# Attention on one NeuronCore: transposes of the probabilities ahead of the value products in every step

## Chip, cores and metric

One NeuronCore of a Trainium2 chip runs the whole program. The metric is the device time of one execution in microseconds; of several executions the median counts.

## What is computed

Four blocks work on x of 32 sequences x 32 tokens x 512 channels: a state-space convolution with a ternary feed-forward, grouped-query attention over a paged cache with eight experts behind it, and two low-rank blocks. The change lies in the attention alone. Cut to that:

```
q = rope(rmsnorm(x @ Wq.T)); k = rope(rmsnorm(x @ Wk.T)); v = x @ Wv.T   # 32 query heads, 8 key heads, D = 128
k_all = concat([k_cache[block_table], k])      # 512 cached keys + 32 new ones
v_all = concat([v_cache[block_table], v])
scores = einsum('bqhd,bkhd->bhqk', q, k_all) * SCALE      # 4 query heads share a key head
scores = where(valid, scores, -1e30)
probs = softmax(scores)
o = einsum('bhqk,bkhd->bqhd', probs, v_all)
```

## The kernel before

The attention phase works on 256 units: 32 sequences (B) times 8 key heads (HK). A unit has 128 query rows (4 query heads x 32 tokens) and 544 keys (512 of the cache, 32 new). Nothing schedules it: each engine's instruction stream is written out by hand, `unit_steps` (L1137) unrolls 16 steps (two sequences) for the start, puts 16 steps in a loop that runs 14 times, and unrolls 16 again for the end. Semaphores alone hold the engines together. Every engine goes through its steps in order, and a step n works on different units on different engines:

- **TensorE** (`step`, L1391): `score(n)` (L1351) makes the scores of unit n in two pieces of 256 and 288 keys with three passes each (L114 to L116), into PSUM tile a_sc, two buffers. `mix(n-4)` (L1376) multiplies the transposed probabilities of unit n-4 with the values: four blocks of 128 cached keys (L1388) and one of new keys (L1389) into a_oo. `turn(n-2)` (L1365) transposes the probabilities of unit n-2: four blocks of cached keys (L1374) into a_tpm, two buffers, and the 32 new keys (L1375) into a_tpn, whose two halves lie in one tile.
- **VectorE** (`step`, L1311): adds mask and takes the row's extreme from a_sc into a_sm (L1321, the negated scores); low parts of the keys of unit n+2 (L1303); in one step of eight it makes the next sequence's mask (L1297); then it waits for the exponentials of unit n, takes the reciprocal of their sum (L1330), and only behind that `move_new(n-2)` copies a_tpn into a_ptn (L1286); low parts of queries (L1309).
- **ScalarE** (`step`, L1250): waits for a_sm of unit n, exponential into a_pr with the sum (L1257); `move_out(n-4)` copies a_oo into a_ob (L1230); `move_main(n-2)` copies a_tpm into a_ptm (L1224); high parts of keys of unit n+3 (L1240) and of queries of unit n+4 (L1249).
- **GpSimd** (L1206): multiplies a_pr with the reciprocal into a_pn, which `turn` reads; it also issues the indirect loads of values (L1091). SyncE loads keys, queries and new values and stores outputs.

What `turn` and `mix` wait for, and what each lets go:

```
def turn(n, u):                      # L1365
    pe.wait_ge(normed, n + 1)
    if not early(n, 2): pe.wait_ge(moved_m, n - 1)
    if not early(n, 1): pe.wait_ge(moved_n, n)      # move_new of unit n - 1
...
def mix(n, u, s, h, i):              # L1376
    pe.wait_ge(moved_m, n + 1)
    pe.wait_ge(moved_n, n + 1)
    if not early(n, 1): pe.wait_ge(o_moved, n)      # move_out of unit n - 1
```

So the transposes of unit n-2 in step n wait for VectorE's copy of unit n-3, which VectorE makes in its step n-1, behind the reciprocal of unit n-1. The products of unit n-4 in step n wait for ScalarE's copy of the output of unit n-5, made in its step n-1, behind the exponential of unit n-1.

Of the kernel before, what the change touches and what calls it, by code (L numbers as in the profile page):

```python
# [31 lines left out]
HQ, HK = 32, 8  # L32
# [46 lines left out]
def early(n, k):  # L79

    return isinstance(n, int) and n < k
# [30 lines left out]
def three_passes(nc, out, w_hi, w_lo, x_hi, x_lo, start, stop):  # L112

    nc.tensor.matmul(out, w_hi, x_hi, start=start, stop=False)  # L114
    nc.tensor.matmul(out, w_hi, x_lo, start=False, stop=False)  # L115
    return nc.tensor.matmul(out, w_lo, x_hi, start=False, stop=stop)  # L116
# [978 lines left out]
def attention_phase(nc, d, g, cache):  # L1095
# [7 lines left out]
    with ExitStack() as ctx:  # L1103
# [25 lines left out]
        NU = B * HK  # L1129
        TURN = 2 * HK  # L1130
        PAGES_ALL = NPP + 1
        LOW_AHEAD, HIGH_AHEAD = 2, 3
        TURN_LAG, MIX_LAG = 2, 4
# [3 lines left out]
        def unit_steps(eng, step):  # L1137

            for u in range(TURN):
                step(u, u, 0)  # L1140
            with eng.Fori(1, B // 2 - 1) as i:
                for u in range(TURN):
                    step(i * TURN + u, u, i)
            last = B // 2 - 1
            for u in range(TURN):
                step(last * TURN + u, u, last)

        def pages(part, first, last):

            return part[:, first * PSIZE:last * PSIZE].rearrange("p (j k) -> p j k", k=PSIZE)  # L1150
# [5 lines left out]
        def exists(n, by):  # L1156
            return not isinstance(n, int) or n + by < NU

        def ahead(n, u, i, by):

            return (n + by, u + by, i) if u + by < TURN else (n + by, u + by - TURN, i + 1)

        with nc.Block() as block:
# [53 lines left out]
            @block.scalar  # L1217
            def _(act):
                def move_main(n, q):

                    act.wait_ge(turned, n + 1)
                    if not early(n, 4):
                        act.wait_ge(mixed, n - 3)
                    nc.scalar.activation(ptm[q][:], tpm[q % 2][:], ACT.Copy).then_inc(moved_m, 1)  # L1224

                def move_out(n, v, s, h):
                    act.wait_ge(mixed, n + 1)
                    if h == 0 and not early(n, 2 * HK):
                        act.wait_ge(stored[s], (n - s * HK))
                    nc.scalar.activation(ob[s][:, h, :], oo[:, v, :], ACT.Copy).then_inc(o_moved, 1)  # L1230

                def high_keys(n, u, i):

                    v, slot, h = u % RING, u // HK, u % HK
                    if h == 0:
                        act.wait_ge(k_in[slot], (i + 1) * (16 * NPP))
                        act.wait_ge(qk_in[slot], (i + 1) * 32)
                    if not early(n, RING):
                        act.wait_ge(scored, n - (RING - 1))
                    nc.scalar.activation(pages(kh[v], 0, PAGES_ALL), kb[slot][:, :, h, :], ACT.Copy).then_inc(high, 1)  # L1240

                def high_queries(n, s, h, i):

                    if h == 0:
                        act.wait_ge(qk_in[s], (i + 1) * 32)
                    if not early(n, TURN):
                        act.wait_ge(scored, n - (TURN - 1))
                    queries = slice(h * G, (h + 1) * G)
                    nc.scalar.activation(qh[s][:, queries], qk[s][:, queries], ACT.Copy).then_inc(q_high, 1)  # L1249

                def step(n, u, i):
                    s, h = u // HK, u % HK
                    act.wait_ge(shifted, n + 1)
                    if not early(n, 2):
                        act.wait_ge(normed, n - 1)
                    v = u % 2
                    nc.scalar.activation(pr[v][:], sm[v][:], ACT.Exp, bias=mx[:, v:v + 1], scale=-1.0,  # L1257
                                         accum_out=den[:, v:v + 1]).then_inc(exped, 1)
                    if not early(n, MIX_LAG):
                        w = (u - MIX_LAG) % TURN  # L1260
                        move_out(n - MIX_LAG, w % 2, w // HK, w % HK)
                    if not early(n, TURN_LAG):
                        move_main(n - TURN_LAG, (u - TURN_LAG) % 4)
                    if exists(n, HIGH_AHEAD):
                        high_keys(*ahead(n, u, i, HIGH_AHEAD))
                    if exists(n, Q_AHEAD):
                        m, w, j = ahead(n, u, i, Q_AHEAD)
                        high_queries(m, w // HK, w % HK, j)

                for n in range(Q_AHEAD):  # L1270
                    high_queries(n, 0, n, 0)
                for n in range(HIGH_AHEAD):
                    high_keys(n, n, 0)
                unit_steps(act, step)
                for u in range(TURN - MIX_LAG, TURN):
                    move_out(NU - TURN + u, u % 2, 1, u % HK)
                    if u < TURN - MIX_LAG + TURN_LAG:
                        move_main(NU - TURN + u + (MIX_LAG - TURN_LAG), (u + MIX_LAG - TURN_LAG) % 4)

            @block.vector  # L1280
            def _(dve):
# [70 lines left out]
            @block.tensor  # L1352
            def _(pe):
                def score(n, u, s, h, i):
                    v, r = u % 2, u % RING
                    pe.wait_ge(low, n + 1)
                    pe.wait_ge(q_low, n + 1)
                    if not early(n, 2):
                        pe.wait_ge(shifted, n - 1)
                    queries = slice(h * G, (h + 1) * G)  # L1360
                    for keys in (slice(0, HALF - FRONT), slice(HALF - FRONT, KEYS)):
                        last = three_passes(nc, sc[v][:, FRONT + keys.start:FRONT + keys.stop], qh[s][:, queries], ql[s][:, queries],
                                            kh[r][:, keys], kl[r][:, keys], True, True)
                    last.then_inc(scored, 1)

                def turn(n, u):
                    v = u % 2
                    pe.wait_ge(normed, n + 1)
                    if not early(n, 2):
                        pe.wait_ge(moved_m, n - 1)  # L1370
                    if not early(n, 1):
                        pe.wait_ge(moved_n, n)
                    for j in range(VCH):
                        nc.tensor.transpose(tpm[v][:, j, :], pn[v][:, j * P:(j + 1) * P], g["ident"][:])  # L1374
                    nc.tensor.transpose(tpn[:, v, :], pn[v][:, CACHE:KEYS], g["ident"][:]).then_inc(turned, 1)  # L1375

                def mix(n, u, s, h, i):

                    v = u % 2
                    if h == 0:  # L1380
                        pe.wait_ge(v_in[s], (i + 1) * (16 * VCH))
                        pe.wait_ge(vn_in[s], (i + 1) * 16)
                    pe.wait_ge(moved_m, n + 1)
                    pe.wait_ge(moved_n, n + 1)
                    if not early(n, 1):
                        pe.wait_ge(o_moved, n)
                    for j in range(VCH):
                        nc.tensor.matmul(oo[:, v, :], vb[s][:, j, h * D:(h + 1) * D], ptm[u % 4][:, j, :], start=j == 0, stop=False)  # L1388
                    nc.tensor.matmul(oo[:, v, :], vn[s][:, h * D:(h + 1) * D], ptn[u % 4][:], start=False, stop=True).then_inc(mixed, 1)  # L1389

                def step(n, u, i):  # L1391
                    score(n, u, u // HK, u % HK, i)
                    if not early(n, MIX_LAG):
                        w = (u - MIX_LAG) % TURN
                        mix(n - MIX_LAG, w, w // HK, w % HK, i if u >= MIX_LAG else i - 1)
                    if not early(n, TURN_LAG):
                        turn(n - TURN_LAG, u % 2)

                unit_steps(pe, step)
                last = B // 2 - 1  # L1400
                for u in range(TURN - MIX_LAG, TURN):
                    mix(NU - TURN + u, u, 1, u % HK, last)
                    if u < TURN - MIX_LAG + TURN_LAG:
                        turn(NU - TURN + u + (MIX_LAG - TURN_LAG), u % 2)

# [534 lines left out]
def program(nc, d, out, upto=99):  # L1942
    Core.used.clear()
    with ExitStack() as ctx:
# [75 lines left out]
        if upto > 1:  # L2020
            cache = CacheLoads(nc, ca, d, g)
            project_phase(nc, d, g, cache)
            attention_phase(nc, d, g, cache)
# [125 lines left out]
```

## Time and profile before

| | |
|---|---|
| median of 3 runs | 1806.52 us (1806.27 to 1807.14) |
| the profiled execution, its own time | 1805.77 us |
| its span | 1804.1 us |
| TensorE matmul busy | 1606.6 us, 89% of the span |
| TensorE weight load busy | 1405.9 us, 78% |
| VectorE / ScalarE / GpSimd busy | 1158.9 / 872.3 / 681.7 us |
| attention phase on TensorE | 627.7 us to about 1259 us |

In the rows, PE is TensorE's matmuls, PEld its weight loads, DVE VectorE, ACT ScalarE, POOL GpSimd. A row of the timeline gives the start in us from the span's start, the duration in us, the engine, the line, the operation, what it writes and reads, and for an instruction before which its engine sat idle, how long and who released it. Matmuls overlap each other and their weight loads; of a row of several (x8) the duration is from the first's start to the last's end.

### The profile page before, as it was taken

The numbers are of one execution on the slowest core, as the hardware profiler recorded it, in microseconds if no ns is written. First come the engines' busy times: TensorE is split into PE (matmuls) and PEld (weight loads), VectorE is DVE, ScalarE is ACT, GpSimd is POOL, SyncE is SP. The second block draws the span as 40 slices with busy tenths as digits, with TensorE's granted clock in tenths as the row PEclk, the third lists the DMA queues.
The fourth block names the chain that finished last, engine by engine and source line by source line (L and its number), as shares of the span: only waits on it lengthen the run. The fifth ranks groups of instructions, "written<-read, shape, count | busy, mean of one in ns | idle before, by whom it ended". The sixth has DMA issues, their size and how long they took to land. (4 is left out here: it accounts for less than half of the span.)

```text
span 1804.1 us, 34346 instructions
## 1 busy us (share of the span) xinstructions
PE 1606.6 (89%) x9858; PEld 1405.9 (78%) x9858; DVE 1158.9 (64%) x2953; ACT 872.3 (48%) x2028; POOL 681.7 (38%) x682
## 2 busy tenths in 40 slices
PE   0789995999999799999999999999799974769988
PEld 0768774888888699999999999998688843547767
DVE  7344443899997188888888888876345533743673
ACT  1012201554554299999999999987011122621110
POOL 1022213555665145555555555553322215630000
PEclk9999997999999899999999999999899987979999
DMA  3611064434434378888888888884444456920212
GB/s 111 211 47 47 23 194 153 133 111 128 128 118 134 139 244 276 280 294 276 274 296 284 272 290 292 267 272 144 140 141 140 138 217 237 339 88 2 69 53 92
DMA packets 222210, 320.04 MB, mean 177 GB/s; under 512 B 20707, under 2 KB 164739, under 8 KB 219844
## 3 DMA queue, kind: packets, MB, share of 16 engines
q1 hardware_dynamic: 201236, 244.02, 41.2%
q0 software_dynamic: 20912, 75.25, 12.4%
q8 instruction: 32, 0.52, 0.1%
q14 instruction: 30, 0.25, 0.0%
HBM read 265.11 MB, written 54.08 MB: 177 GB/s over the span
## 5 line engine op out<-in xcount | busy, mean ns | idle before, releaser
L1206 POOL TENSOR_SCALAR a_pn<-a_pr,a_rc 128x544 f32<-128x544 f32 x256 | 197.6, 772 | 275.1 <-DVE a_rc L1330 271.2
L1388 PE MATMUL a_oo<-a_ptm,a_vb 128*128 128x128 f32 x2048 | 271.2, 275 | 3.9 <-DMA a_vb<-in_v_rows,a_vidx 1.8
L1388 PEld LDWEIGHTS a_oo<-a_ptm,a_vb 128*128 128x128 f32 x2048 | 253.0, 191 | 8.1 <-issue 6.0
L1321 DVE CUSTOM_DVE_ANT_0 a_sm<-a_sc,a_mask 128x544 f32<-128x544 f32 x256 | 185.4, 724 | 51.3 <-PE a_sc L116 44.9
L1257 ACT ACTIVATE a_pr<-a_sm,a_mx 128x544 f32<-128x544 f32 x256 | 192.1, 751 | 53.3 <-DVE a_mx L1321 50.8
L1303 DVE TENSOR_TENSOR a_kl<-a_kb,a_kh 128x544 fp32r<-128x544 f32 x256 | 186.1, 727 | 0.4 <-ACT a_kh L1240 0.4
L114 PE MATMUL a_sc<-a_kh,xh 128*128 128x256 f32 (+1 forms) x512 | 169.3, 331 | 10.1 <-DVE a_kl L1303 10.1
L114 PE MATMUL q_acc<-q_wh,xh 128*128 128x512 f32 x384 | 159.5, 415 | 9.7 <-POOL q_wl L895 9.3
L1240 ACT ACTIVATE a_kh<-a_kb 128x544 fp32r<-128x544 f32 x256 | 166.8, 652 | 0.0
L1374 PE MATMUL a_tpm<-ident_sb,a_pn 128*128 128x128 f32 x1024 | 153.7, 273 | 1.9 <-DVE a_ptn L1286 1.5
L116 PE MATMUL q_acc<-q_wh,xl 128*128 128x512 f32 x384 | 153.2, 399 | 0.0
L115 PE MATMUL q_acc<-q_wl,xh 128*128 128x512 f32 x384 | 152.5, 397 | 0.0
L1224 ACT ACTIVATE a_ptm<-a_tpm 128x512 f32<-128x512 f32 x256 | 150.5, 588 | 0.9 <-PE a_tpn L1375 0.8
L115 PE MATMUL a_sc<-a_kl,xh 128*128 128x256 f32 (+1 forms) x512 | 148.1, 289 | 0.0
L116 PE MATMUL a_sc<-a_kh,xh 128*128 128x256 f32 (+1 forms) x512 | 147.9, 289 | 0.0
L905 POOL TENSOR_TENSOR q_qr<-q_qc,q_qs 128x512 f32<-128x512 f32 x80 | 103.1, 1288 | 107.8 <-PE q_tp L1042 77.1
L1091 POOL DMA_INDIRECT a_vb<-in_v_rows,a_vidx x128 | 133.2, 1040 | 25.8 <-issue 24.0
L1374 PEld LDWEIGHTS a_tpm<-ident_sb,a_pn 128*128 128x128 f32 x1024 | 120.4, 142 | 2.3 <-issue 1.7
L114 PE MATMUL wo_acc<-slots_hi,wo_mh 128*128 128x512 f32 x256 | 102.6, 401 | 14.5 <-DVE wo_ml L1433 14.5
L114 PEld LDWEIGHTS a_sc<-a_kh,xh 128*128 128x128 f32 x512 | 97.7, 191 | 14.0 <-DVE a_kl L1303 10.8
L472 POOL TENSOR_TENSOR slots_lo<-slots_raw,slots_hi 128x512 fp32r<-128x512 f32 x32 | 50.6, 1582 | 143.2 <-ACT slots_hi L468 143.2
L116 PE MATMUL wo_acc<-slots_hi,wo_ml 128*128 128x512 f32 x256 | 102.4, 400 | 0.0
(293 smaller groups left out, 3787.7 us busy)
## 6 DMA issues: line engine op xcount, KB each, us to landing
a_kb<-in_kT_pages SPq DMA_DIRECT2D x512, 128.0 KB, 4.5
qk_scr<-q_st SPq DMA_DIRECT2D x80, 256.0 KB, 2.3
gu_raw<-in_w_gu SPq DMA_DIRECT2D x33, 512.0 KB, 3.8
a_qk<-qk_scr SPq DMA_DIRECT2D x32, 512.0 KB, 5.9
o_scr<-a_ob SPq DMA_DIRECT2D x32, 512.0 KB, 4.3
wo_o<-o_scr SPq DMA_DIRECT2D x8, 2048.0 KB, 8.5
e_raw<-in_w_e SPq DMA_DIRECT2D x30, 512.0 KB, 5.8
q_raw<-in_w_qkv SPq DMA_DIRECT2D x12, 1024.0 KB, 5.3
```

The costliest lines, as they stand in the source:

```text
L114: nc.tensor.matmul(out, w_hi, x_hi, start=start, stop=False)
L115: nc.tensor.matmul(out, w_hi, x_lo, start=False, stop=False)
L116: return nc.tensor.matmul(out, w_lo, x_hi, start=False, stop=stop)
L1091: self.nc.gpsimd.indirect_dma_start(self.values[s][:, j, :], None, self.d["v_rows"], bass.IndirectOffsetOnAxis(ap=self.rows[s][:, j:j + 1] ...
L1206: nc.gpsimd.tensor_scalar(pn[v][:], pr[v][:], rc[:, v:v + 1], 1.0, ALU.mult, ALU.mult).then_inc(normed, 1)
L1224: nc.scalar.activation(ptm[q][:], tpm[q % 2][:], ACT.Copy).then_inc(moved_m, 1)
L1240: nc.scalar.activation(pages(kh[v], 0, PAGES_ALL), kb[slot][:, :, h, :], ACT.Copy).then_inc(high, 1)
L1257: nc.scalar.activation(pr[v][:], sm[v][:], ACT.Exp, bias=mx[:, v:v + 1], scale=-1.0, accum_out=den[:, v:v + 1]).then_inc(exped, 1)
L1303: nc.vector.tensor_tensor(pages(kl[v], 0, PAGES_ALL), kb[slot][:, :, h, :], f32(pages(kh[v], 0, PAGES_ALL)), ALU.subtract).then_inc(low, 1)
L1321: nc.vector.tensor_tensor_reduce(out=sm[v][:], in0=sc[v][:, SCORES], in1=mask[s][:], scale=-ATT_SCALE, scalar=3e38, op0=ALU.add, op1=ALU.m ...
L1374: nc.tensor.transpose(tpm[v][:, j, :], pn[v][:, j * P:(j + 1) * P], g["ident"][:])
L1388: nc.tensor.matmul(oo[:, v, :], vb[s][:, j, h * D:(h + 1) * D], ptm[u % 4][:, j, :], start=j == 0, stop=False)
```

## The change

Inside each step, TensorE issues `turn(n-2)` ahead of `mix(n-4)`, and ScalarE `move_main(n-2)` ahead of `move_out(n-4)`. The last steps behind the loop are swapped in the same way. No instruction, wait or buffer is added or removed; VectorE, GpSimd and SyncE keep their streams.

```diff
@@ ScalarE, step
+                    if not early(n, TURN_LAG):
+                        move_main(n - TURN_LAG, (u - TURN_LAG) % 4)
                     if not early(n, MIX_LAG):
                         w = (u - MIX_LAG) % TURN
                         move_out(n - MIX_LAG, w % 2, w // HK, w % HK)
-                    if not early(n, TURN_LAG):
-                        move_main(n - TURN_LAG, (u - TURN_LAG) % 4)
@@ ScalarE, the end
-                    move_out(NU - TURN + u, u % 2, 1, u % HK)
                     if u < TURN - MIX_LAG + TURN_LAG:
                         move_main(NU - TURN + u + (MIX_LAG - TURN_LAG), (u + MIX_LAG - TURN_LAG) % 4)
+                    move_out(NU - TURN + u, u % 2, 1, u % HK)
@@ TensorE, step
                     score(n, u, u // HK, u % HK, i)
+                    if not early(n, TURN_LAG):
+                        turn(n - TURN_LAG, u % 2)
                     if not early(n, MIX_LAG):
                         w = (u - MIX_LAG) % TURN
                         mix(n - MIX_LAG, w, w // HK, w % HK, i if u >= MIX_LAG else i - 1)
-                    if not early(n, TURN_LAG):
-                        turn(n - TURN_LAG, u % 2)
@@ TensorE, the end
-                    mix(NU - TURN + u, u, 1, u % HK, last)
                     if u < TURN - MIX_LAG + TURN_LAG:
                         turn(NU - TURN + u + (MIX_LAG - TURN_LAG), u % 2)
+                    mix(NU - TURN + u, u, 1, u % HK, last)
```

On TensorE, from the scores of one step to those of the next (a_sc1 is a unit's scores, a_pn1 the probabilities of the unit two before it, a_ptm1 the transposed ones of the unit four before it; the names in brackets are the semaphores waited for), before:

```order
L114 MATMUL a_sc1<-a_kh1,xh 128x256 [waits att_shifted,att_q_low,att_low]
L115 MATMUL a_sc1<-a_kl1,xh 128x256
L116 MATMUL a_sc1<-a_kh1,xh 128x256
L114 MATMUL a_sc1<-a_kh1,xh 128x288
L115 MATMUL a_sc1<-a_kl1,xh 128x288
L116 MATMUL a_sc1<-a_kh1,xh 128x288
L1388 MATMUL a_oo<-a_ptm1,a_vb0 128x128 [waits att_o_moved,att_moved_n,att_moved_m]
L1388 MATMUL a_oo<-a_ptm1,a_vb0 128x128 x3
L1389 MATMUL a_oo<-a_ptn1,a_vn0 128x128
L1374 MATMUL a_tpm1<-ident_sb,a_pn1 128x128 [waits att_moved_n,att_moved_m,att_normed]
L1374 MATMUL a_tpm1<-ident_sb,a_pn1 128x128 x3
L1375 MATMUL a_tpn<-ident_sb,a_pn1 32x128
```

and the same step on TensorE in the changed kernel:

```order
L116 MATMUL a_sc1<-a_kh1,xh 128x288
L1374 MATMUL a_tpm1<-ident_sb,a_pn1 128x128 [waits att_moved_n,att_moved_m,att_normed]
L1374 MATMUL a_tpm1<-ident_sb,a_pn1 128x128 x3
L1375 MATMUL a_tpn<-ident_sb,a_pn1 32x128
L1388 MATMUL a_oo<-a_ptm1,a_vb0 128x128 [waits att_o_moved,att_moved_n,att_moved_m]
L1388 MATMUL a_oo<-a_ptm1,a_vb0 128x128 x3
L1389 MATMUL a_oo<-a_ptn1,a_vn0 128x128
L114 MATMUL a_sc0<-a_kh2,xh 128x256 [waits att_shifted,att_q_low,att_low]
```

The transposes, with their three waits, now stand directly behind the scores, and the products behind them. On ScalarE, from one exponential to the next, before:

```order
L1257 ACTIVATE a_pr0,a_den<-a_sm0,a_mx 128x544 [waits att_normed,att_shifted]
L1230 ACTIVATE a_ob0<-a_oo 128x128 [waits att_mixed]
L1224 ACTIVATE a_ptm2<-a_tpm0 128x512 [waits att_turned]
L1240 ACTIVATE a_kh3<-a_kb0 128x544 [waits att_scored]
L1249 ACTIVATE xh<-a_qk1 128x128 [waits att_qk_in1]
```

and the same stretch of ScalarE in the changed kernel:

```order
L1257 ACTIVATE a_pr0,a_den<-a_sm0,a_mx 128x544 [waits att_normed,att_shifted]
L1224 ACTIVATE a_ptm2<-a_tpm0 128x512 [waits att_turned]
L1230 ACTIVATE a_ob0<-a_oo 128x128 [waits att_mixed]
L1240 ACTIVATE a_kh3<-a_kb0 128x544 [waits att_scored]
L1249 ACTIVATE xh<-a_qk1 128x128 [waits att_qk_in1]
```

The copy of the output a_ob has moved behind the copy of the transposed probabilities a_ptm.

## Rows read from the trace of the kernel before

**Rows 1.** Busy time in stretches; columns engine busy (x count), PEclk, DMA share, GB/s:
```profile
622.00:640.00 18.00, 9.96 (x64) 8.88 (x65) 12.37 (x36) 12.66 (x31) 8.52 (x12) 0.76 0.96 318
705.50:744.50 39.00, 38.90 (x338) 38.51 (x337) 32.06 (x101) 35.82 (x97) 20.91 (x26) 1.00 0.87 284
1172.80:1245.00 72.20, 70.31 (x610) 69.52 (x609) 57.75 (x180) 64.80 (x174) 37.48 (x45) 1.00 0.76 251
```
**Rows 2.** Waits, 640 to 1245 us; engine, line, released by, us, times, longest:
```profile
DVE a_rc L1330 <- ACT a_pr L1257: 58.0, 217, 0.4
DVE a_sm L1321 <- PE a_sc L116: 42.4, 177, 0.5
...
PEld a_oo L1388 <- issue: 4.1, 15, 0.3
...
PEld a_oo L1388 <- DMA a_vb<-in_v_rows,a_vidx: 2.1, 1, 2.1
```
**Rows 3.** Timeline, one step of TensorE's weight loads, 907.05 to 909.47 us:
```profile
907.05 0.19 PEld L114 LDWEIGHTS a_sc<-a_kh,xh 128*128 128x128 f32 x1
...
907.78 0.99 PEld L1388 LDWEIGHTS a_oo<-a_ptm,a_vb 128*128 128x128 f32 x8
...
908.92 0.47 PEld L1374 LDWEIGHTS a_tpm<-ident_sb,a_pn 128*128 128x128 f32 x4
...
909.47 0.19 PEld L114 LDWEIGHTS a_sc<-a_kh,xh 128*128 128x128 f32 x1
```
**Rows 4.** Timeline of the same stretch, VectorE and ScalarE:
```profile
907.40 0.26 ACT L1230 ACTIVATE a_ob<-a_oo 128x128 f32<-128x128 f32 x1
...
907.56 0.59 ACT L1224 ACTIVATE a_ptm<-a_tpm 128x512 f32<-128x512 f32 x1
907.62 0.28 DVE L1286 COPY a_ptn<-a_tpn 32x128 f32<-32x128 f32 x1
...
908.30 0.72 DVE L1321 CUSTOM_DVE_ANT_0 a_sm<-a_sc,a_mask 128x544 f32<-128x544 f32 x1 [0.20 <-PE a_sc L116]
...
909.07 0.75 ACT L1257 ACTIVATE a_pr<-a_sm,a_mx 128x544 f32<-128x544 f32 x1 [0.19 <-DVE a_mx L1321]
...
909.95 0.16 DVE L1330 RECIPROCAL a_rc<-a_den 128x1 f32<-128x1 f32 x1 [0.27 <-ACT a_pr L1257]
...
910.04 0.28 DVE L1286 COPY a_ptn<-a_tpn 32x128 f32<-32x128 f32 x1
```
**Rows 5.** Timeline, third step of the phase, when there are no products yet:
```profile
635.27 0.26 DVE L1286 COPY a_ptn<-a_tpn 32x128 f32<-32x128 f32 x1
...
635.64 0.42 PEld L1374 LDWEIGHTS a_tpm<-ident_sb,a_pn 128*128 128x128 f32 x4 [1.68 <-issue]
...
635.67 0.63 PE L1374 MATMUL a_tpm<-ident_sb,a_pn 128*128 128x128 f32 x4 [1.48 <-DVE a_ptn L1286]
...
636.14 0.19 PEld L114 LDWEIGHTS a_sc<-a_kh,xh 128*128 128x128 f32 x1
```
**Rows 6.** Timeline, the first step of a loop round:
```profile
900.24 0.99 PEld L1388 LDWEIGHTS a_oo<-a_ptm,a_vb 128*128 128x128 f32 x8
...
901.01 0.73 DVE L1321 CUSTOM_DVE_ANT_0 a_sm<-a_sc,a_mask 128x544 f32<-128x544 f32 x1 [0.47 <-PE a_sc L116]
...
901.86 0.75 ACT L1257 ACTIVATE a_pr<-a_sm,a_mx 128x544 f32<-128x544 f32 x1 [0.51 <-DVE a_mx L1321]
...
902.60 0.26 ACT L1230 ACTIVATE a_ob<-a_oo 128x128 f32<-128x128 f32 x1
...
902.97 0.97 PEld L1388 LDWEIGHTS a_oo<-a_ptm,a_vb 128*128 128x128 f32 x8 [0.27 <-issue]
```
**Rows 7.** Timeline, a step with the mask:
```profile
912.62 0.99 PEld L1388 LDWEIGHTS a_oo<-a_ptm,a_vb 128*128 128x128 f32 x8
...
914.42 0.57 DVE L1297 TENSOR_SCALAR a_mask<-keyidx_sb,a_length 128x544 f32<-128x544 f32 x1
...
914.99 0.26 DVE L1286 COPY a_ptn<-a_tpn 32x128 f32<-32x128 f32 x1
```
**Rows 8.** Timeline, the last transposes and the last two groups of products:
```profile
1255.37 0.47 PEld L1374 LDWEIGHTS a_tpm<-ident_sb,a_pn 128*128 128x128 f32 x4
...
1256.07 0.97 PEld L1388 LDWEIGHTS a_oo<-a_ptm,a_vb 128*128 128x128 f32 x8 [0.16 <-issue]
```

## The prediction

> **What bounds the kernel now.** I read the busy time by stretches first, to see where the change acts. In the attention, one round of 16 steps (705.5 to 744.5 us) shows weight loads on TensorE for 38.51 of 39.00 us, at a granted clock of 1.00 (2.4 GHz) [rows 1]; VectorE has 32.06, ScalarE 35.82. So TensorE has next to no idle time, and 256 steps of some 2.43 us make the phase. The list of waits then says what the little idle time is: TensorE waits before the value products 15 times, 4.1 us in all, and once 2.1 us for a load of values [rows 2]. VectorE and ScalarE wait far more (58.0 us for the exponential, 42.4 us for scores), which costs nothing as long as TensorE is fed. Last I read the timeline of one step, because a full engine can be just about to wait. TensorE's weight loads start at 907.05 (scores), 907.78 (products), 908.92 (transposes) and 909.47 (next scores) [rows 3]: scores take 0.73 us, products 1.14, transposes 0.55, together 2.42.
>
> How near are the waits? Taking 0 at 907.78, the instant at which the engine leaves the scores, the chain behind these scores is [rows 4]: masked scores start at 0.52 (908.30), the exponential at 1.29 (909.07), the reciprocal at 2.17 (909.95), the copy a_ptn at 2.26, ending at 2.54 (910.32). The transposes of the next step wait for this copy. Before, they come at 2.42 + 1.14 = 3.56, 1.02 us behind the copy's end. The products wait for the output copy a_ob, which starts as the exponential ends and ends 0.24 us before 907.90, at 907.66, and the products start at 907.78, 0.12 later. That wait has no room at all, and it is the one that shows: at the first step of each loop round VectorE starts the masked scores 0.77 after the products instead of 0.52, the a_ob copy ends at 902.86, and the products start only at 902.97 [rows 6].
>
> **The change, part by part.** No work is added, so TensorE's 2.42 us per step stay. What moves is the deadline of each wait.
>
> 1. Output copy to products. A release from ScalarE costs TensorE 0.11 us (902.86 to 902.97 [rows 6]), so of the 0.12 us above 0.01 is room. ScalarE now makes the a_ptm copy (0.59 us) first, so the a_ob copy ends up to 0.59 later, and the products stand 0.55 later: short by up to 0.03 us, which any delay of the transposes ahead of the products covers. ScalarE's copies themselves wait for nothing new: the transposes now end earlier, and the products of a step end about 1.14 + 0.55 + 0.3 = 2.0 us after the scores are left, while ScalarE reaches the a_ob copy only behind the exponential (1.29 + 0.75 = 2.04) and the a_ptm copy. Cost: nothing; the stall of item 2 hides it, and without that stall it is rival C.
>
> 2. New-key copy to transposes. The transposes now want to start at 2.42 after the previous step's zero. The copy ends at 2.54. What a release costs on TensorE stands in the one place where transposes follow scores at once, at the start of the phase, while there are no products: copy ends at 635.53, weight load starts at 635.64, so 0.11 us, and the profile names the copy as the releaser [rows 5]. So L = 2.54 + 0.11 = 2.65 is needed and 2.42 is there: short by 0.23 us, in every step. The Trainium skill (Advanced Engine Details and Errata, Network/Comms) puts the reading of a semaphore by a sequencer at 50 to 100 ns; with its low end L would be 2.59 and the sum below 0.06 / 2 x 256, some 8 us, less. The trace shows a little more than the upper end, and for this very wait, so its 0.11 stands [rows 5].
>
>  What a shortage of 0.23 costs per step is not 0.23. Call T(k) the start of the transposes in step k. Scores of step k+1 are left at T(k) + 2.42. The copy that T(k+2) waits for follows from those scores, so T(k+2) is at least T(k) + 2.42 + 2.65 = T(k) + 5.07: two steps share one shortage. After a stall TensorE catches up a little: from stalled transposes to the next scores it took 0.50 us (635.64 to 636.14 [rows 5]) against 0.55 (908.92 to 909.47 [rows 3]). So two steps take 5.07 - 0.05 = 5.02, one step 2.51, which is 0.09 more than 2.42. Over 256 steps: 0.09 x 256 = 23 us. This is the term on which all hangs.
>
> 3. The mask. In 32 steps VectorE makes a mask (0.57 us) ahead of the reciprocal; the copy then ends at 915.25, 2.63 after 912.62 [rows 7], 0.09 later than usual. The 1.02 us hid this; now it costs between half (two steps share it) and all: 32 x 0.045 to 32 x 0.09, 1.4 to 2.9 us. I take 2.
>
> 4. The round's first step. Its delay, (901.01 - 900.24) - 0.52 = 0.25 at the masked scores and 0.08 more at the exponential (0.85 behind them against 0.77) [rows 4, 6], costs TensorE 0.27 us each now, 4.1 us in all [rows 2]. It is in the new chain just as well, 0.33 against 0.27, shared or not: 0.17 to 0.33. Net between -2 and +1 us; I take 0.
>
> 5. The end. Behind the last transposes before stand two groups of products (the first at 1256.07 [rows 8]); now three. One more group is 1.14 us, part of it under the copies that the last group waits for: 0 to 1.1, I take 1.
>
> 6. SyncE and GpSimd keep their streams. GpSimd's normalising waits for transposes of two units before, which now end earlier. The load of values that once held the products up (2.1 us [rows 2]) does so as before. A stall of this size leaves the clock alone: the stretch from 1172.8 to 1245 us has that gap in it and a granted clock of 1.00 [rows 1], while 0.76 shows only where TensorE was busy for 9.96 of 18 us.
>
> Sum: 23 + 2 + 0 + 1 = 26 us on the profiled execution's 1805.77, 1831.8; the median of the runs lies 0.75 above that execution, so the forecast is 1832.5 us. Bounds: were the release only half as dear as in [rows 5, 6] (0.05), L would be 2.59, a step (2.42 + 2.59 - 0.05) / 2 = 2.48, and the sum 15.4 + 1.4 - 2 + 0 = 15; without any catching up, 2.535 a step, and with the small terms at their upper ends, it is 29.4 + 2.9 + 1 + 1.1 = 34.
>
> **The rivals.**
>
> A. The engine is full, so order does not matter: 1806.5 us. For it: weight loads fill 98.7% of a round [rows 1], and the change leaves their number alone. The Trainium skill says so too (Perfetto Trace Analysis, Identifying the Most-Contended Engine): the engine with the highest occupancy, TensorE judged by its weight loads, is the one to optimise. Against it: full only means that the waits were just met. The deadline of the transposes moves by 1.14 us, and 1.02 less the release, 0.91, was the room. Chance 0.05.
>
> B. Faster. The only wait that held TensorE up in the rounds is the one for a_ob before the products, 4.1 us [rows 2]. If the copy a_ptn comes in time (the chain from scores to copy would have to be 0.23 us shorter than in the rows, for instance because ScalarE and VectorE are less in each other's way when TensorE's transposes fall elsewhere), the round's delays fall into the room of 0.55 us that the products got, and 4.1 us go: 1806.5 - 4.1 = 1802.4, more if the plain 2.42 is itself held by that wait (0.01 x 256 = 2.6, 1799.8). For it: the products sit exactly on that wait in every step, which looks like more than chance. It decides if L is at most 2.42. Against it: copy and transposes stand with their release in the very order of the change in [rows 5]. Chance 0.08.
>
> C. The a_ob copy takes over. If the transposes are in time but the products are not: a_ob ends at 2.04 + 0.59 + 0.26 = 2.89, released at 3.00, wanted at 2.42 + 0.55 = 2.97, 0.03 us in each of 256 steps, 7.7 us: 1814. Chance 0.04.
>
> D. Every step pays the whole shortage: 0.23 x 256 = 59 us, 1865. It would need the scores to be held back by the same copy in the same step, or a further wait on VectorE that grows with it. Against it: nothing in the scores' waits moves, and masked scores wait for the scores only. Chance 0.03.
>
> That the change does not do what it says is not open: both streams show the swap.
>
> **How the numbers follow.** My forecast has 0.80. The range 1814 to 1843 takes in C, both bounds of the sum (1821.5 and 1841) and a little for stalls that add up otherwise; A, B and D are left out (0.16) and a few in a hundred of my own case. A measurement of this kernel can tell about 0.2% (3.6 us) from no change. Slower by more: my case, C and D, 0.87; within: A, 0.05; faster: B, 0.08.
>
> **What would show each step.** In the profile after, the timeline of a step should have TensorE's weight loads at scores, transposes, products; transposes 0.11 us behind the end of a copy a_ptn, with a gap of 0.1 to 0.2 us before them in every step or in every other one, and rounds of 16 steps in about 40.5 us against 38.95. The waits should list transposes waiting for DVE a_ptn some 200 times or more, 20 to 30 us in all, and no longer products 15 times. The clock stays 1.00. I am wrong if the transposes start without a gap (A, B), if the gap stands before the products (C), or if steps take 2.6 us or more (D).

## The result, and the profile after

The changed kernel takes 1825.95 us (median of 6, 1823.96 to 1828.38) against 1806.83 us before: ratio 1.0108, 95% interval 1.0097 to 1.0119, 19.1 us slower. The forecast was 1832.5 us, slower, range 1814 to 1843. Its profiled execution took 1828.38 us, 22.6 more than the profiled one before (1805.77); 19.3 of these lie in the attention, and the rest lies in phases whose code is the same in both.

The timeline of two steps of the changed kernel, TensorE's weight loads with the copies of VectorE and ScalarE between them:

```profile
926.44 0.28 DVE L1286 COPY a_ptn<-a_tpn 32x128 f32<-32x128 f32 x1
...
926.60 0.19 PEld L116 LDWEIGHTS a_sc<-a_kh,xh 128*128 128x128 f32 x1
...
926.71 0.27 ACT L1230 ACTIVATE a_ob<-a_oo 128x128 f32<-128x128 f32 x1
...
926.83 0.42 PEld L1374 LDWEIGHTS a_tpm<-ident_sb,a_pn 128*128 128x128 f32 x4
...
927.33 0.97 PEld L1388 LDWEIGHTS a_oo<-a_ptm,a_vb 128*128 128x128 f32 x8
...
928.96 0.28 DVE L1286 COPY a_ptn<-a_tpn 32x128 f32<-32x128 f32 x1
...
929.04 0.19 PEld L116 LDWEIGHTS a_sc<-a_kh,xh 128*128 128x128 f32 x1
...
929.35 0.42 PEld L1374 LDWEIGHTS a_tpm<-ident_sb,a_pn 128*128 128x128 f32 x4
...
934.31 0.42 PEld L1374 LDWEIGHTS a_tpm<-ident_sb,a_pn 128*128 128x128 f32 x4
...
939.29 0.42 PEld L1374 LDWEIGHTS a_tpm<-ident_sb,a_pn 128*128 128x128 f32 x4
```

These answer to [rows 3, 4]. The copy a_ptn ends at 926.72 and 929.24, and each time the transposes start 0.11 us later, 926.83 and 929.35. This step is 2.52 us instead of 2.42. Others are shorter, and they alternate: two ordinary steps together take 4.98 us (934.31 to 939.29), 2.49 each. The last weight load of the scores starts at 929.04; a group follows such a load at 0.13 when nothing holds it (907.65 to 907.78 before), so the gap is 0.18 us here and 0.10 in the step before. Products start at once behind the transposes, though the a_ob copy (926.98) comes only 0.35 us ahead of them. Over the whole phase 220 of the 256 groups of transposes start late and 0.11 or 0.12 us behind the end of an a_ptn copy. The first group of each round is late as well, but only 0.04 to 0.06 us behind the copy. Most of the other 22 have no gap before them.

The first transposes of two successive rounds, each behind the round's slow first step:

```profile
911.87 0.42 PEld L1374 LDWEIGHTS a_tpm<-ident_sb,a_pn 128*128 128x128 f32 x4 [0.42 <-issue]
...
952.10 0.31 PEld L1374 LDWEIGHTS a_tpm<-ident_sb,a_pn 128*128 128x128 f32 x3 [0.42 <-issue]
```

A round is 40.23 us; before, from products at 902.97 [rows 6] to the same place in the next round, 941.91, it was 38.94. The difference is 1.29 us per 16 steps, 20.6 us over 256. In the waits from 640 to 1265 us (columns as in [rows 2]):

```profile
ACT a_pr L1257 <- DVE a_mx L1321: 70.6, 231, 0.7
DVE a_sm L1321 <- PE a_sc L116: 69.7, 227, 0.7
DVE a_rc L1330 <- ACT a_pr L1257: 59.0, 215, 0.4
...
PEld a_tpm L1374 <- issue: 13.4, 56, 0.6
PE a_tpm L1374 <- ACT a_ptm L1224: 3.3, 14, 0.4
...
PEld a_tpm L1374 <- POOL a_pn L1206: 0.5, 2, 0.3
```

VectorE waits 69.7 us for scores instead of 42.4, ScalarE 70.6 us for VectorE's masked scores instead of 46.7: starved engines behind a TensorE that is stalled by a chain through both. The wait before the products is gone. The stall that now sets the time is listed under "issue", 56 times, because most of these gaps are too small for a bracket (926.83 and 929.35 have none). Where the list does name a releaser, a_ptm, the timeline of that step says otherwise:

```profile
911.26 0.58 ACT L1224 ACTIVATE a_ptm<-a_tpm 128x512 f32<-128x512 f32 x1
...
911.48 0.28 DVE L1286 COPY a_ptn<-a_tpn 32x128 f32<-32x128 f32 x1
...
911.90 0.63 PE L1374 MATMUL a_tpm<-ident_sb,a_pn 128*128 128x128 f32 x4 [0.21 <-ACT a_ptm L1224]
```

Of the two copies a_ptm ends later, at 911.84. But `turn(n)` waits for `moved_m` n - 1 only, and this a_ptm copy is number n: the one that the transposes need was made a step earlier. The a_ptn copy ends at 911.76, 0.11 before 911.87.

### The profile page after: what moved, and what is told of

It is laid out like the page before. It is cut to its first block and busy times, and to the rows that moved or that the text cites. A ratio compares the mean times of both kernels' runs of the same rounds, so it can differ in the third digit from the quotient of the medians.

```text
span 1826.7 us, 34332 instructions
## 1 busy us (share of the span) xinstructions
PE 1625.8 (89%) x9858; PEld 1404.6 (77%) x9858; DVE 1155.5 (63%) x2953; ACT 870.9 (48%) x2028; POOL 680.1 (37%) x682
## 5 line engine op out<-in xcount | busy, mean ns | idle before, releaser
L1388 PEld LDWEIGHTS a_oo<-a_ptm,a_vb 128*128 128x128 f32 x2048 | 248.8, 192 | 4.5 <-issue 1.4
L1374 PE MATMUL a_tpm<-ident_sb,a_pn 128*128 128x128 f32 x1024 | 160.0, 279 | 5.9 <-ACT a_ptm L1224 4.6
L1374 PEld LDWEIGHTS a_tpm<-ident_sb,a_pn 128*128 128x128 f32 x1024 | 109.3, 141 | 30.4 <-issue 16.3
L114 PEld LDWEIGHTS a_sc<-a_kh,xh 128*128 128x128 f32 x512 | 98.2, 192 | 11.2 <-DVE a_kl L1303 11.1
L115 PE MATMUL wo_acc<-slots_lo,wo_mh 128*128 128x512 f32 x256 | 102.6, 401 | 0.0
```

## The experiments

All change the order, or add instructions, in the attention only. Each ratio is against the kernel before, run on the same chip.

**1. The copy ahead of the exponential's wait.** VectorE of the changed kernel:

```diff
+                    if not early(n, TURN_LAG):
+                        move_new(n - TURN_LAG, (u - TURN_LAG) % 4)
                     dve.wait_ge(exped, n + 1)
                     if not early(n, 2):
                         dve.wait_ge(normed, n - 1)
                     nc.vector.reciprocal(rc[:, v:v + 1], den[:, v:v + 1]).then_inc(inverse, 1)
-                    if not early(n, TURN_LAG):
-                        move_new(n - TURN_LAG, (u - TURN_LAG) % 4)
```

> The changed kernel, with VectorE's copy a_ptn moved ahead of its wait for the exponential. Theory (the transposes wait for this copy, which stands behind the reciprocal): the copy then ends some 0.3 us before the exponential does, the transposes start without a gap, steps fall back to 2.42 us, and the time is 1800 to 1810 us, a gap being left at most at the first step of a round, before the products. Rival (the new order costs on TensorE itself, or through ScalarE's order of copies): the time stays at 1820 to 1828 us with steps of 2.5 us.

Measured 1808.17 us, ratio 1.001 (1.000 to 1.002). The copy's place behind the reciprocal is the cause: with the copy moved up, some 1 us of the 19 is left. A timeline of it; the copy ends at 950.00, 0.35 us before the transposes:

```profile
949.73 0.27 DVE L1286 COPY a_ptn<-a_tpn 32x128 f32<-32x128 f32 x1
...
950.09 0.16 DVE L1332 RECIPROCAL a_rc<-a_den 128x1 f32<-128x1 f32 x1
...
950.35 0.49 PEld L1374 LDWEIGHTS a_tpm<-ident_sb,a_pn 128*128 128x128 f32 x4
950.44 0.26 ACT L1230 ACTIVATE a_ob<-a_oo 128x128 f32<-128x128 f32 x1
...
950.91 0.97 PEld L1388 LDWEIGHTS a_oo<-a_ptm,a_vb 128*128 128x128 f32 x8
```

Here the transposes no longer stall while ScalarE keeps its new order, which is the case of rival C. The a_ob copy ends at 950.70 and the products start 0.21 us later, without a gap; a release takes 0.11. So the products have 0.1 us of room in an ordinary step. They wait only at the first step of a round, and the transposes only in the two steps with a mask: a round takes 39.06 us, against 38.94 before.

**2. Each half of the change alone.** `step` and the end of ScalarE as before with TensorE's new order, and the reverse:

```diff
@@ tensor_only against the changed kernel: ScalarE, step (the end likewise)
-                    if not early(n, TURN_LAG):
-                        move_main(n - TURN_LAG, (u - TURN_LAG) % 4)
                     if not early(n, MIX_LAG):
                         w = (u - MIX_LAG) % TURN
                         move_out(n - MIX_LAG, w % 2, w // HK, w % HK)
+                    if not early(n, TURN_LAG):
+                        move_main(n - TURN_LAG, (u - TURN_LAG) % 4)
@@ scalar_only against the changed kernel: TensorE, step (the end likewise)
-                    if not early(n, TURN_LAG):
-                        turn(n - TURN_LAG, u % 2)
                     if not early(n, MIX_LAG):
                         w = (u - MIX_LAG) % TURN
                         mix(n - MIX_LAG, w, w // HK, w % HK, i if u >= MIX_LAG else i - 1)
+                    if not early(n, TURN_LAG):
+                        turn(n - TURN_LAG, u % 2)
```

> Only TensorE's order is changed, ScalarE copies outputs first as before. Theory: the wait for VectorE's copy sets the step, ScalarE's order has no part in it, so 1823 to 1829 us, the same as the whole change, steps of 2.51 us. Rival (ScalarE's order has a share of the cost): under 1818 us. A third way: ScalarE, which now has to wait for the later products ahead of its other copies, falls behind: over 1832 us.

Measured 1825.61 us, ratio 1.0102 (1.0086 to 1.0117), rounds of 40.2 us: TensorE's order is the whole cost. ScalarE does wait for the products of its own step now (4.2 us, 15 times), and has room for it.

> Only ScalarE's order is changed, TensorE keeps products ahead of transposes. Theory: the products wait for the output copy, with 0.01 us of room and within one step; the copy comes 0.48 us later (start to start of the two copies), so nearly all of it is paid in every step: 0.47 x 252 = 118 us, about 1925 us, steps of 2.89 us, with the gap before the products. Rival (ScalarE's copies have room): 1803 to 1812 us.

Measured 1910.38 us, ratio 1.0571 (1.0552 to 1.059), 103 us: far from harmless, but 15 us short of the expectation. Its timeline shows which chain it is:

```profile
948.96 0.97 PEld L1388 LDWEIGHTS a_oo<-a_ptm,a_vb 128*128 128x128 f32 x8 [0.48 <-ACT a_ptm L1224]
...
950.61 0.27 PE L1375 MATMUL a_tpn<-ident_sb,a_pn 128*32 128x128 f32 x1
...
950.92 0.60 ACT L1224 ACTIVATE a_ptm<-a_tpm 128x512 f32<-128x512 f32 x1 [0.37 <-PE a_tpn L1375]
...
951.42 0.27 ACT L1230 ACTIVATE a_ob<-a_oo 128x128 f32<-128x128 f32 x1
...
951.80 0.97 PEld L1388 LDWEIGHTS a_oo<-a_ptm,a_vb 128*128 128x128 f32 x8 [0.40 <-ACT a_ptm L1224]
```

ScalarE's a_ptm copy now waits for the transposes of the same step, which stand last (to 950.88); a_ob follows at 951.42 and releases the next products at 951.80, 2.84 us after 948.96. (The bracket names a_ptm, which ended 0.17 us before a_ob; the products start 0.11 us behind a_ob.) That loop passes through one step only, products to products, and pays in full. I had the chain through the exponential, 2.89; once products are late, the scores they hang on were left earlier, so that chain shares its shortage over two steps. By the prediction's numbers that makes (2.42 + 3.00) / 2 = 2.71 us a step, an estimate, and this other one, 2.84, binds. The two halves of the change belong together in this sense: the ScalarE half is harmless only when TensorE transposes first.

**3. The size of the shortage.** Two spare reciprocals into a tile `a_spare` between reciprocal and copy, in both orders:

```diff
                     nc.vector.reciprocal(rc[:, v:v + 1], den[:, v:v + 1]).then_inc(inverse, 1)
+                    for w in range(2):
+                        nc.vector.reciprocal(spare[:, w:w + 1], den[:, v:v + 1])
```

> The changed kernel with two spare reciprocals of 128x1 on VectorE between the reciprocal and the copy a_ptn, each 0.09 to 0.13 us from start to start, so that the copy ends 0.18 to 0.26 us later. Theory (two steps share one shortage): half of it per step, 0.09 to 0.13, which is 23 to 33 us on top of 1826: 1849 to 1859 us. Rival (each step pays in full): 46 to 67 us on top, 1872 to 1893 us. Rival (the copy does not bind): 1826 us.

Measured 1839.47 us, ratio 1.0182 (1.0166 to 1.0197), 13 us over the change by the ratios. That is below the range expected, because the two delay the copy by less than expected:

```profile
950.49 0.16 DVE L1331 RECIPROCAL a_rc<-a_den 128x1 f32<-128x1 f32 x1 [0.27 <-ACT a_pr L1258]
950.57 0.20 DVE L1333 RECIPROCAL a_spare<-a_den 128x1 f32<-128x1 f32 x2
...
950.69 0.28 DVE L1287 COPY a_ptn<-a_tpn 32x128 f32<-32x128 f32 x1
```

and two successive steps of it:

```profile
933.40 0.42 PEld L1377 LDWEIGHTS a_tpm<-ident_sb,a_pn 128*128 128x128 f32 x4 [0.25 <-issue]
...
938.48 0.42 PEld L1377 LDWEIGHTS a_tpm<-ident_sb,a_pn 128*128 128x128 f32 x4 [0.26 <-issue]
```

The copy starts 0.20 us behind the reciprocal instead of 0.09 (910.04 - 909.95 [rows 4]), 0.11 later. Half of that over 256 steps is 14 us, all of it 28; 13 were measured, and the two intervals leave some 5 us on either side. The trace shows the sharing itself: two steps take 5.08 us where the changed kernel has 4.98, so both together pay the 0.1 us once.

> The kernel before with the same two spare reciprocals as delay_new, which delay the copy a_ptn by 0.12 us per step. Theory (room 0.9 us): 1804 to 1809 us. Rival (a later copy, or a busier VectorE, costs in any order): 13 us more, as in delay_new, 1820 us.

Measured 1807.02 us, ratio 1.0005 (0.9996 to 1.0015). The same delay is free in the old order.

> The changed kernel with VectorE's copy a_ptn directly ahead of the reciprocal, behind the same wait: the copy ends 0.08 us earlier and nothing else is easier. Theory (two steps share one shortage): 0.04 us per step, 10 us in all, 1814 to 1818 us. Rival (each step pays its own in full): 0.08 us per step, 20 us, 1805 to 1808 us. Rival (the copy has no part in it): 1826 us.

Its diff moves the two lines of `move_new` from behind the reciprocal to directly ahead of it. Measured 1822.57 us, ratio 1.0094 (1.0079 to 1.0108), so 2.5 us less than the change by the ratios, whose intervals overlap; in the profiles a round is 39.93 us against 40.23, 4.8 us over 16 rounds. The time excludes "each in full" and misses the range expected from "shared"; alone it could not be told from "no part". The rounds can: in the loop they take 39.91 to 39.95 us here and 40.21 to 40.25 in the change. The gain is half of what I expected. In ordinary steps the rule holds. Successive transposes of this kernel:

```profile
935.70 0.42 PEld L1374 LDWEIGHTS a_tpm<-ident_sb,a_pn 128*128 128x128 f32 x4
...
938.17 0.43 PEld L1374 LDWEIGHTS a_tpm<-ident_sb,a_pn 128*128 128x128 f32 x4
...
940.59 0.43 PEld L1374 LDWEIGHTS a_tpm<-ident_sb,a_pn 128*128 128x128 f32 x4
```

These two steps take 4.89 us, 2.445 each, where the change has 4.98, 2.49 each: 0.045 less, where half is 0.04 and all 0.08. What the expectation left out are other steps. In the mask's two steps of a round the copy did not come earlier, counted from the instant at which the scores are left: it ended at 2.66 and 2.59 us (medians), against 2.63 and 2.60 in the change. In the three steps behind the first of a round it did not either (2.52 to 2.54 in both kernels); why is open. With 2.55 for ordinary steps, those, and 0.33 for the first step put into the rule of the prediction's item 2 one step after another, a round comes to 40.0 us, and for the change to 40.4.

> The changed kernel with six spare reciprocals instead of two. Two delayed the copy by 0.12 us and cost 13 us of time; six should delay it by about 0.36 us. Theory (two steps share one shortage): 0.18 x 256 = 46 us on top of 1826, 1868 to 1876 us. Rival (each step in full): 92 us, about 1918 us.

Measured 2037.54 us, ratio 1.1292 (1.1274 to 1.131): 211 us over the change, outside both. The waits and the instruction queue of its profile:

```profile
DVE a_sm L1322 <- issue: 138.1, 14, 11.1
```

```profile
q14 instruction: 98, 0.80, 0.1%
```

At the start of each round of the loop but the first, 13 times, VectorE sat idle for 10.2 to 11.1 us before its first masked scores (the 14th wait of the line is one of 0.34 us at the first round). It was released by nothing but its own queue, and q14 moved 98 packets where every kernel with the shorter loop has 30. So this run measures something else, and the next one tests it:

> The kernel before with six spare reciprocals in every step of VectorE, as in delay_new6, which took 211 us more than the changed kernel. Theory: VectorE's loop of 16 steps has become too long for what its queue holds, and it loads instructions in every round (98 packets of the instruction queue against 30), about 11 us in each of 14 rounds, with the time that TensorE then runs at its lower clock: over 1950 us in the old order too, though there the copy has 0.9 us of room. Rival (the delay of the copy by 0.36 us did it): under 1812 us.

Measured 2000.49 us, ratio 1.1082 (1.106 to 1.1105), 97 packets, 14 waits of VectorE for issue, 144.2 us. Again 13 of them are long, 10.8 to 11.9 us, and one is 0.2. The order has little to do with it. Of the 195 us, 144 are these waits. The granted clock of 40 us windows with such a wait in them was 0.83 (705 to 745 us) and 0.88 (900 to 940), where the kernel before has 1.00, so part of each was spent at the lower of the two levels, 1.2 GHz, while or after TensorE stood still. That the rest of the 195 us comes from it is argued, not shown. For the question of halves the run of six says nothing.

**4. A version that keeps both rooms.** The copy first, and ScalarE's old order with TensorE's new one:

> TensorE's new order, ScalarE's old one (outputs first), and VectorE's copy a_ptn ahead of its wait for the exponential. Theory: both waits of TensorE now have room (the copy a_ptn ends before the exponential; the output copy ends 2.30 us after the scores are left, released at 2.41, and the products come at 2.97), so the 0.3 us at the first step of each round go too, 4 us in all: 1801 to 1805 us, no gap before products. Rival (ScalarE, which takes the output of the same step's products first, waits and falls behind): 1806 to 1815 us.

Measured 1806.68 us, ratio 1.000 (0.9988 to 1.0012). That lies above the range expected. The products' waits were gone from its list, so ScalarE does not fall behind, and still a round took 38.93 us. The missing 0.3 us sat in two steps of 16, the transposes 2.61 and 2.60 us apart: `move_new` stood behind `make_mask`.

> The kernel before with VectorE's copy a_ptn ahead of its wait for the exponential. There the copy had 0.9 us of room, so theory: no change, 1804 to 1809 us. If the copy ahead costs something by itself (it may have to wait for the transposes of its own step, which come last in this order and end 0.3 us after VectorE would want to copy), the reciprocal is late, and with it only GpSimd: up to 1812 us.

Measured 1804.01 us, ratio 0.9992 (0.9981 to 1.0003): no difference that can be told. So the copy's place matters only in the new order.

> As copy_first_tensor_only (TensorE's new order, ScalarE's old one), but VectorE's copy a_ptn also stands ahead of the mask, directly behind the low keys. In copy_first_tensor_only the only long steps left were two in a round, 2.54 and 2.61 us, where the mask delays the copy. Theory: they go, a round of 16 takes 38.65 us against 38.93, 4.5 us in all, so 1801 to 1804 us. Rival (the long steps are TensorE's own): 1805 to 1808 us.

```diff
                     if exists(n, LOW_AHEAD):
                         low_keys(*ahead(n, u, i, LOW_AHEAD))
+                    if not early(n, TURN_LAG):
+                        move_new(n - TURN_LAG, (u - TURN_LAG) % 4)
                     if next_batch and h == 5:
                         make_mask(i * 2 + (s + 1), 1 - s)
```

Measured 1802.55 us, ratio 0.9981 (0.9969 to 0.9993). One round of its transposes:

```profile
902.12 0.49 PEld L1374 LDWEIGHTS a_tpm<-ident_sb,a_pn 128*128 128x128 f32 x4
...
940.79 0.49 PEld L1374 LDWEIGHTS a_tpm<-ident_sb,a_pn 128*128 128x128 f32 x4
```

38.67 us, 2.417 per step, no gap in it: TensorE's own time, and the floor of a round with this work.

> As copy_before_mask, with TensorE's order behind the loop (the last four steps without scores) as in the kernel before. There the new order ends 6.0 us after the last transposes against 4.2. Theory: 1.8 us less than copy_before_mask, 1799 to 1803 us. Rival (the last transposes start later by as much): no difference.

Measured 1800.46 us, ratio 0.9973 (0.9962 to 0.9983). The attention from the first scores to the last a_ob copy took 626.9 us in its profile against 627.0 without the old end, so the end is worth 0.1 us and the rival was right: transposes that stand earlier in a step also stand further from its end. The 2 us between the two medians are no more than the intervals allow for. Both beat the kernel before, by 3 to 5 us.

## Why the prediction was right, and where it was not

- **What bounds.** Right: a full TensorE whose waits are just met. That the order on a full engine does not matter (rival A) was wrong here: weight loads filled 98.7% of a round and the swap cost 19 us. The Trainium skill (Perfetto Trace Analysis, Identifying the Most-Contended Engine) says which engine to optimise first, and TensorE was that engine; that its order is then free was the rival's own step.
- **Item 2, the new-key copy.** Right in place, chain and sharing. The release is 0.11 or 0.12 us in row after row; the 50 to 100 ns of the Trainium skill (Advanced Engine Details and Errata, Network/Comms) are slightly low for it. With their low end the forecast would have been 1825, nearer to the result, but for a reason that these rows contradict; only the first step of a round shows some 0.05. That copy is the cause is shown by copy_first_new; that each 0.1 us of it costs about half per step by delay_new. The size was 4 us too high, and this is the largest term that was mis-sized: 23 forecast, some 19 measured (2.49 against a free step of 2.417, over 256 steps). In the changed kernel the copy ends 2.52 us after the scores are left, not 2.54. And TensorE catches up by 0.07 us behind a stall, not 0.05: from stalled transposes to the instant at which the next scores are left it takes 2.34 us (median), from unstalled ones 2.41. (2.417 + 2.63 - 0.07) / 2 is 2.49.
- **Rival B.** Its condition, a copy that comes in time, was met in copy_before_mask, with ScalarE's old order: 1802.55 us, where rival B had 1802.4.
- **Item 1 and rival C.** Right that ScalarE's swap costs nothing under the stall (tensor_only is as slow). The a_ob copy did not hold the products inside the loop. Rival C's own sum, a shortage of 0.03 us without the stall, was wrong: copy_first_new has 0.1 us of room there. The sum put the whole a_ptm copy, 0.59 us, ahead of the a_ob copy, which starts 0.48 behind the start of the other.
- **Items 3 and 4, mask and first step.** The round as a whole grew by 1.29 us, which is 20.6 in all where items 2, 3 and 4 together had 25. With 19 for item 2 some 2 us are left for the mask and the first step together, as forecast (2 + 0). The two steps at a round's start take 5.18 us (2.83 and 2.35) against 4.98 elsewhere, so the first step costs 0.20 us a round where it cost 0.29 before. The remaining 0.2 us a round, 3 us in all, lie in the four steps behind it and in those with a mask. In copy_first_tensor_only the mask alone did cost, about 0.13 us each time, because there the other steps had room.
- **Item 5, the end.** Priced at 1 us; the pair of runs with old and new end shows 0.1.
- **Item 6.** Wrong in one part: "the load of values that once held the products up does so as before". It did not: the 2.1 us wait for a_vb [rows 2] is not in the profile after. In both profiles, and in that of copy_before_mask, GpSimd stands idle once for 2.6 to 2.7 us ahead of one load of values near the end of the loop. Before, the products then wait 2.1 us for a_vb. In the two others the transposes wait instead, for a_pn from GpSimd: 0.3 and 0.2 us in the change, 1.1 in copy_before_mask. What makes GpSimd stand there, and what sets the price, is open.
- **Sum.** In the profiles the attention phase went from 631.9 us (627.68 to 1259.59) to 651.2 (627.33 to 1278.52), 19.3 more: 20.6 of rounds, 2.1 less for the load, 0.8 at the start, at the end and in the waits for a_pn. Forecast 26. Of the 7 us between them, 4 are the size of item 2, and 2.1 the load of item 6.
- **What would show it.** The order of the weight loads, the gaps of 0.1 to 0.2 us, the clock (1.00 from 700 to 1260 us) and the round (40.5 forecast, 40.23 measured) came as written. The list of waits did not: it was to show transposes waiting for a_ptn some 200 times and 20 to 30 us; it shows 13.4 us under "issue" in 56 waits, though the timeline has the 220 late groups. The list counts idle time from the end of the weight load before (929.23 for the transposes at 929.35), and the 0.12 us that are left of a gap of 0.18 are too small to be in it.

## What to carry to other kernels

Before moving a group of instructions on a full engine, write down for each of its waits how long ahead of it the release comes; the swap is free only if every group that moves up keeps room. In these runs a chain that returned to the engine two steps later cost half its shortage per step, and one that closed within a step cost all of it. Look behind which wait the releasing instruction stands on its own engine: here a 0.28 us copy that needed nothing from the exponential stood behind it, and moving that copy alone took the loss from 19 us to about 1, and together with ScalarE's old order and a place ahead of the mask it gave 3 to 5 us of gain.

## What the runs showed of the hardware that was not expected

**A loop of VectorE that became too long.** With the 16 steps' code of the changed kernel, and with 32 instructions more (delay_new), q14, the instruction queue, moves 30 packets. With 96 more it moves 97 or 98, and VectorE waits 10.2 to 11.9 us at 13 of the loop's 14 round starts, all but the first (144.2 us in delay_old6). Both fit a loop whose code is loaded again at each jump back; at what length between 32 and 96 more instructions that begins was not measured.

**The release.** From the end of a copy on VectorE or ScalarE to the start of the weight load on TensorE that waits for it, the rows show 0.11 or 0.12 us, in the changed kernel 220 times. At the first step of each round it is 0.04 to 0.06 (14 times), also in tensor_only and, behind ScalarE's copy, in scalar_only; why is open.

**Catching up.** Behind a stall TensorE leaves the next scores 0.07 us sooner than without one, counted from the start of the transposes (2.34 against 2.41 us, medians of the changed kernel).
